# A fused block on one core: value products ahead of the next scores, weight quantization at a slot's start, output projection a slot sooner

## The diff under test

Within an iteration's slots (s is its first):

- `s2_PV` moves in slot s + 4 from key 4, behind the scores of the next iteration, to key 0.5, ahead of them.
- `s2_ET` moves from slot s + 5 to s + 4, and `s2_O` from s + 6, key 4.45, to s + 5, key 5.6 (for the first iteration from s + 8 to s + 7).
- The second half's exponential moves from key 4.0 to 4.6 of its slot.
- `w_abs` and `w_quant` move from the end of their slot to its start (key 0.3).
- `w_T(n)` is no longer issued by the quantization of tile n + 1, one slot later, but in the slot of its own quantization at key 4.5.

```diff
@@ w_quant(n)
         if n == 32:
             w_gamma()
-        else:
-            w_T(n - 1)
@@ for i in range(ni)
         for b in range(2):
-            at(s + 1, 3.0 + b, lambda i=i, b=b: s2_exp(i, b))
+            at(s + 1, 3.0 + 1.6 * b, lambda i=i, b=b: s2_exp(i, b))
             at(s + 2 + b, 2.7, lambda i=i, b=b: s2_PT(i, b))
-        at(s + 4, 4, lambda i=i: s2_PV(i))
+        at(s + 4, 0.5, lambda i=i: s2_PV(i))
         at(s + 4, 0, lambda i=i: res_load(i))
-        at(s + 5, 5.5, lambda i=i: s2_ET(i))
-        at(s + 6 if i else s + 8, 4.45, lambda i=i: s2_O(i))
+        at(s + 4, 5.5, lambda i=i: s2_ET(i))
+        at(s + 5 if i else s + 7, 5.6, lambda i=i: s2_O(i))
@@ for n in range(64)
         if n < 32:
-            at(s + 3, 3.9, lambda n=n: w_abs(n))
+            at(s + 3, 0.3, lambda n=n: w_abs(n))
         else:
-            at(s + 3, 4.5, lambda n=n: w_quant(n))
+            at(s + 3, 0.3, lambda n=n: w_quant(n))
+            at(s + 3, 4.5, lambda n=n: w_T(n))
     B3 = B2 + 4 * ni
-    at(B3 - 1, 9, lambda: w_T(63))
```

## What the kernel has to compute

```python
# self attention (x: 2048 rows x 512)
Q, K, V = (heads(WQ), heads(WK), heads(WV))
score = jnp.einsum('bhqd,bhkd->bhqk', Q, K) / jnp.sqrt(jnp.asarray(D_K, x.dtype))
score = score + mask
score = score - jnp.max(score, axis=-1, keepdims=True)
score = jnp.exp(score)
score = score / jnp.sum(score, axis=-1, keepdims=True)
out = jnp.einsum('bhqk,bhkd->bhqd', score, V)
return out.transpose(0, 2, 1, 3).reshape(B, S, E) @ WO
...
# feed-forward weights
gamma = jnp.mean(jnp.abs(W)) + EPS
Ws = W / gamma
Wq = jnp.sign(Ws) * jnp.minimum(jnp.round(jnp.abs(Ws)), 1.0)
```

## Baseline

| | |
|---|---|
| median of three runs | 1124.6 us (1123.21 to 1125.88) |
| the profiled execution: its time, its span | 1122.38 us, 1120.2 us |
| mean granted TensorE clock, share of full | 0.969 |
| TensorE products busy | 956.8 us, 85% |
| VectorE busy | 688.4 us, 61% |
| ScalarE busy | 453.0 us, 40% |
| 610 to 660 us: TensorE busy, granted clock | 46.56 us, 1.00 |
| 660 to 710 us: TensorE busy, granted clock | 42.67 us, 0.93 |
| 760 to 810 us: TensorE busy, granted clock | 43.53 us, 0.90 |
| 810 to 860 us: TensorE busy, granted clock | 36.80 us, 0.86 |
| masks and maxima on VectorE, one iteration (737.77 to 740.63) | 2.86 us |
| one quantization on VectorE (L1035, L1038) | 0.48 + 0.75 us |

### Its profile

The page is one execution under the profiler, slowest core; times in us unless marked ns, Lnnn a source line. Parts: engine busy times, 40 slices in busy tenths (PEclk is TensorE's granted clock), DMA queues, the critical chain, the costliest instruction groups (busy, mean ns, idle before and its releaser), DMA issues.

```text
span 1120.2 us, 22904 instructions
## 1 busy us (share of the span) xinstructions
PE 956.8 (85%) x7466; PEld 809.4 (72%) x7466; DVE 688.4 (61%) x1352; ACT 453.0 (40%) x972; POOL 441.0 (39%) x572
## 2 busy tenths in 40 slices
PE   0898879888788888779798988889869999999996
PEld 0787757676676767668688887778647888888885
DVE  3587666766766767764545554655556665565554
ACT  2565445554455545444323232434363322322321
POOL 1354444444444444410212111111016767667663
PEclk9999999999999999979799998999879999999999
DMA  5532233221223222411534443334331111101101
GB/s 167 156 92 55 71 89 95 89 60 59 84 83 92 72 80 73 158 38 40 170 116 112 114 136 95 107 108 108 107 118 38 58 34 52 57 29 57 57 19 50
DMA packets 96769, 95.11 MB, mean 85 GB/s; under 512 B 41634, under 2 KB 58099, under 8 KB 96371
## 3 DMA queue, kind: packets, MB, share of 16 engines
q1 hardware_dynamic: 96016, 93.19, 28.3%
q10 hardware_dynamic: 578, 0.13, 0.1%
q0 software_dynamic: 32, 0.02, 0.0%
HBM read 76.45 MB, written 12.66 MB: 80 GB/s over the span
## 4 chain that ended last, share of the span: by engine, by line
PE 66%; DVE 15%; issue 10%; ACT 3%; DVEq 2%; ACTq 1%; POOL 1%; DMA 1%; SPq 0%; POOLq 0%
PE bank L244 52%; PE bank L219 9%; PE bank L240 4%; DVE f L233 3%; DVE f L507 2%; DVE f L930 2%; DVEq L74 1%; ACT f L230 1%; ACTq L74 1%; ACT f L412 1%; PE bank L529 1%; DVE f L974 1%; DVE f L470 1%; DMA f<-in_L_attn_WO_dram 1%; DVE f L641 1%
## 5 line engine op out<-in xcount | busy, mean ns | idle before, releaser
L244 PE MATMUL bank<-f,f 128*128 128x512 f32 (+3 forms) x5544 | 762.0, 312 | 62.4 <-issue 24.5
L244 PEld LDWEIGHTS bank<-f,f 128*128 128x128 f32 (+2 forms) x5544 | 596.5, 173 | 165.9 <-issue 67.6
L233 DVE TENSOR_TENSOR f<-bank,f 128x512 fp32r<-128x512 f32 x291 | 194.4, 686 | 129.9 <-ACT f L230 127.9
L219 PE MATMUL bank<-f,f 128*128 128x128 f32 x1152 | 170.3, 282 | 62.9 <-DVE f L619 28.7
L230 ACT ACTIVATE f<-bank 128x512 fp32r<-128x512 f32 x291 | 167.1, 593 | 110.3 <-PE bank L219 105.5
L219 PEld LDWEIGHTS bank<-f,f 128*128 128x128 f32 x1152 | 136.8, 145 | 90.1 <-DVE f L619 29.8
L936 POOL TENSOR_TENSOR f<-f,f 128x512 f32<-128x512 f32 x32 | 33.4, 1043 | 219.0 <-DVE f L933 219.0
L1153 ACT ACTIVATE f<-bank 128x512 f32<-128x512 f32 x64 | 38.3, 599 | 175.5 <-PE bank L244 175.5
L1176 POOL TENSOR_TENSOR f<-f,f 128x512 f32<-128x512 f32 x62 | 79.7, 1285 | 67.4 <-DVE f L1172 67.4
L468 POOL TENSOR_TENSOR f<-f,f 128x512 f32<-128x512 f32 x32 | 41.9, 1310 | 156.6 <-ACTq L74 135.2
L1178 POOL TENSOR_TENSOR f<-f,f 128x512 f32<-128x512 f32 x62 | 80.5, 1299 | 4.9
(11 more groups left out here) (88 smaller groups left out, 819.0 us busy)
## 6 DMA issues: line engine op xcount, KB each, us to landing
f<-in_ctx_dram SPq DMA_DIRECT2D x71, 256.0 KB, 2.8
f<-x_scratch SPq DMA_DIRECT2D x64, 256.0 KB, 3.0
f<-in_x_dram SPq DMA_DIRECT2D x32, 256.0 KB, 3.0
x_scratch<-f SPq DMA_DIRECT2D x32, 256.0 KB, 2.0
f<-in_L_ffn_W_fc_dram SPq DMA_DIRECT2D x32, 256.0 KB, 3.0
f<-in_L_ffn_W_proj_dram SPq DMA_DIRECT2D x32, 256.0 KB, 3.2
f<-in_ktab_dram SPq DMA_DIRECT2D x71, 64.0 KB, 2.0
f<-f SPq DMA_DIRECT2D x64, 64.0 KB, 2.4
```

What stands on the lines that cost most here:

```text
L219: f = lambda e, i=i, a=a: e.transpose(dst[:, i, :], a, ident[0:rows, 0:rows])
L233: return maybe("dve", lambda e: e.tensor_tensor(lo, src, hi.bitcast(F32), ALU.subtract), sem(name + "_lo"), waits, when)
L244: f = lambda e, i=i, a=a, b=b: e.matmul(dst, a, b, start=(first and i == 0), stop=(last and i == n - 1), skip_group_check=check)
```

## Measured

Run time went up by 0.86%.

| | before | after |
|---|---|---|
| median | 1123.9 us (1118.91 to 1125.88, 6 runs) | 1132.88 us (1129.76 to 1136.95, 6 runs) |
| ratio, 95% interval | | 1.0086 [1.0055, 1.0116] |
| profiled execution, its span | 1122.38 us, 1120.2 us | 1136.95 us, 1134.8 us |

The change made the kernel slower by 0.86%.

A forecast was written before the change was run, and what follows sets the result against it. TensorE was taken to set the attention stage's pace, with few waits, all for VectorE or a copy. Gains of 3 + 4.8 + 1.5 + 3.5 = 12.8 us, less about 1, gave 1113 us, 8 times in 10 between 1104 and 1121.

The forecast's parts named there:

- a sum of four gains: Attention stage: 3 + 4.8 + 1.5 + 3.5 = 12.8 us, less about 1 for what other queues take back.
- the step that priced the value products ahead of the scores as a pure gain: First eight iterations: with value products first, the output transposes' waits of 0.99 and 0.64 us go.
- First eight iterations: Output transposes' waits go, projection waits about 0.7 and 0.25 us; gain about 0.35 us each, 3 us over eight.
- First quantization: Weight-sum waits of 1.57 and 1.84 us vanish, and the low clock behind them: 3.3 us plus about 1.5.
- Quantization half: One weight transpose an iteration waits 1.76 us; 1.1 to 1.9 us stay; gain 1 to 2 us over six iterations.
- End of the stage: Feed-forward weight copy starts when the last projection's store lands; projection a slot sooner, so about 3.5 us go.
- The way to the other side: Projection and weight transposes wait 1 us more in 16 iterations, clock falls after: about 1131 us; chance of slower 0.08.

## Afterwards

### Why the prediction was wrong

The prediction was 1113 us, between 1104 and 1121, from a sum of four gains. The change gave 1132.88 us, 0.86% [0.55, 1.16] slower than before.

The main cause is the step that priced the value products ahead of the scores as a pure gain. It counted the wait of the output's transposes that goes, and not that the scores, and with them the masks, maxima, subtraction and exponentials, start 1.3 us later (read in one iteration of the first half and two of the second), and that the low half and the quantization stand behind these. Two kernels that differ only in the place of the value products measured 1116.85 us (0.9954 of before) behind the scores and 1130.2 us (1.0069) ahead of them. Moved to the front on the kernel before, with only a later second exponential beside them, they gave 1134.66 us (1.0116), as much as the whole change lost; that exponential had no effect that its own comparison, with the value products behind the scores, could show.

The delay costs in two places. In the half of the stage in which the weights are summed, the projection waits for the low half of the output's transposes, 1.34 and 0.56 us in turn, where the kernel with the value products behind the scores waits 0.41 us in every other iteration. In the half in which they are quantized, the weight transposes wait 2.15 and 1.80 us for the quantization and not 1.74 and 0.93, and behind the longer of these waits the clock fell in two iterations.

Point by point, for the changed kernel:

- **First eight iterations, 3 us forecast from value products first, less a new wait at the projection.** The new waits at the projection were near in size, 0.79 and 0.49 us against the estimate of 0.7 and 0.25. But the gain did not come from the step that it was credited to. A pair of iterations took 34.66 us and not 35.1, 0.22 us an iteration against 0.35 forecast; two pairs were read, and the stage's first iterations lost what these gained: the half took 144.19 us against 143.95. With the weight work alone moved this half won 3.10 us, and with the attention work alone moved it lost 3.92.
- **First quantization, 4.8 us forecast.** The two waits of 1.57 and 1.84 us for the sum of the weights vanished as said. 1.7 us were won, because the next slot's weight transposes waited 2.61 us for the next quantization, and the projection behind ran in 4.58 us. With these transposes a slot later the stretch won 5.2 us (26.98 to 21.74). The mechanism held and a wait took its place that the sum didn't have.
- **Quantization half, a gain of 1 to 2 us forecast; 7.43 us lost between the tenth iteration and the last.** This is the term with the wrong sign. I took the one wait that I had read, 1.76 us, as that of every iteration; it is that of two of the five before the last two, and the other three waited 0.95 us. The forecast of 1.1 to 1.9 us to stay was close to the new waits (2.15 and 1.77), yet against the true ones of before it meant a loss. I add up TensorE's waits in this stretch by the timeline: 14.0 us before (1.76, 1.54, 0.95, 1.75, 1.54, 0.95, 0.95, 3.96, 0.61) and 18.1 us after (2.15, 1.22, 1.77, 2.15, 1.22, 1.77, 1.77, 4.52, 1.53), 4.1 us more. Two projections at the low clock (4.59 us against 3.05) add 3.1. Together 7.2 of the 7.43.
- **End of the stage, 3.5 us forecast; 4.19 us lost.** The step was that the copy of the feed-forward weights starts when a projection's store has landed, so that an earlier store brings it forward. The store did come earlier, 15.27 us and not 16.20 after the last iteration's weight transposes, and the copy on ScalarE came later, 20.05 us and not 18.85. It started 2.65 us after the store's issue before and 4.78 us after it now, but 2.53 us after ScalarE's own last instruction in both, and in five of the seven other kernels (2.37 and 2.91 us in two). So the store was not what it waited for. What fills the 2.53 us no view shows; the copy waits for a snapshot of all semaphores, one wait instruction for each, which is a likely reason and not shown. The last value products had been put ahead of the feed-forward products as well, and waited 7.02 us for a copy of the probabilities that stands in ScalarE's queue behind 3.71 us of weight copies. With the last iteration alone in its old places this stretch gave back 2.86 us.
- **The way to the other side** was named with its time, 1131 us, and with the low clock. Its size was nearly that of the result, but its mechanism, projection and transposes ahead of what VectorE owes, was only in part the one at work: with the output's transposes and the projection back in their slots the kernel still took 1130.2 us. That the number came so near is luck.

On the clock: in the changed kernel the granted clock over the 7 us around the slow projection is 0.76 of full, a mixture of its two levels, 1.2 and 2.4 GHz, where TensorE had stood idle for 2.15 us just before. With the last iteration alone put back, the same instructions in the same order, with the same wait of 2.15 us, ran at 1.00. So such a place costs about 1.5 us in one execution and nothing in another. The profiled execution of the changed kernel, 1136.95 us, had the lowest mean granted clock of the six (0.963, the others 0.964 to 0.968); that such places are part of why it lies above the median is likely, and not shown. It is not a matter of the length of the wait alone: with the attention work alone moved, a projection behind a wait of 1.41 us (and 0.25 us more for its own operands) took 4.58 us. The Trainium skill, page "TensorE: Matmul & The Clock Gate", section "Part 1: The HAM clock gate", says of a kernel's start that the number of matmuls at the low clock varies from run to run of one kernel. The two traces show such a difference in the middle of one.

What is not settled: the first iterations of the stage lost about 1.1 us after the change (73.75 us before and 74.88 after, from the last projection products ahead of the stage to the first steady pair), which I did not take apart. No kernel was run with the value products behind the scores and the transposes and projection a slot sooner, so what that part is worth by itself is only bounded: the attention work alone is 2.4 us faster than value products first alone, and the changed kernel 2.7 us slower than the one with transposes and projection back; the intervals of each pair overlap. Nor was one run with the value products first and the second exponential in its old place.

### What to carry to other kernels

In a loop whose pieces of work are ordered by hand, ask of each piece that moves to the front what it pushes back: here 1.3 us of products ahead of the scores delayed the whole chain of scores, mask, maximum and subtraction, with what stands behind it in the queues (exponential, high and low half, quantization), and the chain and not the moved piece was what TensorE waited for. Where a wait stays in every variant, put distance between producer and consumer instead of shuffling the producer's queue: the same changed kernel with its weight transposes a slot later took 1112.49 us, 1% under before. Read a wait in more than one iteration before it goes into a sum (0.95 and 1.76 us alternated here), and look at the last iteration by itself, where the next stage's copies stand in the same queues. Before pricing a wait by the name that the profile gives it, compare its length in a second kernel in which that event comes at another time: ScalarE's 2.53 us ahead of the weight copies were put down to a store, and stayed 2.53 us when the store was issued earlier.

### What the runs showed of the hardware that was not expected

In the kernel with the value products first and the transposes and projection back, the second instruction of the quantization (two tensor inputs, 128x512, output in bf16) took 1.41 us when GpSimd's subtraction (two tensor inputs, 128x512 f32) ran beside it, and 0.75 us alone; GpSimd's took 1.21 us and not 1.04. In the changed kernel it was the first one (one tensor input and one scalar) that stretched, 0.89 us against 0.48, with GpSimd's unstretched. These lines of the changed kernel are all engines' in an even iteration:

```profile
727.71 1.04 POOL L936 TENSOR_TENSOR f<-f,f 128x512 f32<-128x512 f32 x1 [0.34 <-DVE f L933]
728.15 0.89 DVE L1033 TENSOR_SCALAR f<-f,f 128x512 bf16<-128x512 f32 x1
...
729.08 0.75 DVE L1036 SCALAR_TENSOR_TENSOR f<-f,f,f 128x512 bf16<-128x512 f32 x1
```

The Trainium skill, page "SBUF — State Buffer", section "Who interferes with whom", says that a VectorE instruction with two SBUF inputs contends with a GpSimd instruction that reads SBUF, and that a `tensor_scalar` can do so in a mode that uses both of VectorE's port pairs; whoever issues first holds the shared pair, and the other fully blocks. That VectorE's instruction is the one that stretches, and that it ends after GpSimd's, agrees with it in both cases (727.19 + 1.41 against 726.84 + 1.21, and 728.15 + 0.89 against 727.71 + 1.04). A full stop until GpSimd's end would have given 0.86 + 0.75 = 1.61 us and 0.60 + 0.48 = 1.08 us; measured were 1.41 and 0.89, 0.2 us less in both. That GpSimd's took 0.17 us more in the first case, though it started first, is only seen, not explained.
